# Attention with scores and V products in groups of four units instead of two

## The edit

Groups hold two, two, and from then on four units, and the V products are those of the one group in front. Ten buffers of exponentials are used in turn: six in P and four in the half of X that held the normed input of the projections. In layer 1, the last four units take the first four buffers again, the load of the next tile of X (into that half) moves from before the attention to its last group of scores, and it waits for the last unit that uses such a buffer. The sum of squares of the last chain of queries moves ahead of the scores of the third group. The first load of feed-forward weights waits for the first output projection of the last stage.

```diff
--- before.py
+++ after.py
@@ -177,9 +177,25 @@
 RING = 6
 
 
-def order_of(layer, t):
-
-    return 2, 2
+def groups_of(n):
+
+    u = UNITS[n]
+    return [u[0:2], u[2:4]] + [u[a:a + 4] for a in range(4, len(u), 4)]
+
+
+def rings(tab):
+
+
+
+    had = {}
+    for row_ in tab:
+        for j, x in enumerate(row_):
+            x.buf = (j if x.n % 2 == 0 or j < len(row_) - 4 else j - 8) % (RING + 4)
+            x.had = had.get(x.buf)
+            had[x.buf] = x
+
+
+rings(UNITS)
 
 
 CHAINS = (("Q0", "K", "Q1", "Q2", "Q3"), ("K", "Q0", "Q1", "Q2", "Q3"))
@@ -231,25 +247,23 @@
                     limit[0] = 192
             else:
                 yield what, n, 0, next(use)
-        if layer and t + 1 < NT:
-            yield "load", t + 1, 0, None
         if n == 2 * NT - 1:
             yield "lxf", 0, 0, None
-        u = UNITS[n]
-        size, lag = order_of(layer, t)
-        groups = [u[a:a + size] for a in range(0, len(u), size)]
+        groups, lag = groups_of(n), 1
         for i in range(len(groups) + lag):
             sums = list(groups[i - 1]) if 0 < i <= len(groups) else []
+            if i == 2:
+                yield "ss", n, 4, None
             for x in groups[i] if i < len(groups) else []:
                 yield "S", n, x, next(use)
                 if sums:
                     yield "ac", n, sums.pop(0), None
             for x in sums:
                 yield "ac", n, x, None
-            if i == 2:
-                yield "ss", n, 4, None
             for x in groups[i - lag] if i >= lag else []:
                 yield "PV", n, x, None
+            if i == len(groups) - 1 and layer and t + 1 < NT:
+                yield "load", t + 1, 0, None
             if i == 1:
                 yield "ss", n, 3, None
 
@@ -447,7 +461,9 @@
 
 def p_of(k, x):
 
-    return k.P[:, (x.i % RING) * 1024:(x.i % RING) * 1024 + 1024]
+    if x.buf >= RING:
+        return k.X[(x.n // 2 + 1) % 2][:, (x.buf - RING) * 1024:(x.buf - RING) * 1024 + 1024]
+    return k.P[:, x.buf * 1024:x.buf * 1024 + 1024]
 
 
 def x_pair(k, buf, j):
@@ -488,7 +504,10 @@
     what, n, i, u = ev
     if what == "load":
         if n:
-            wait_full(e, k, USE[("proj", 2 * n - 1, 4)])
+
+            x = [x for x in UNITS[2 * n - 1] if x.buf >= RING][-1]
+            e.wait_ge(m["pv"], x.i + 1)
+            e.wait_ge(m["acc"], x.nacc)
         for j in range(4):
             e.dma_start(out=x_pair(k, n % 2, j), in_=k.xL[n, :, j * 1024:(j + 1) * 1024]
                         ).then_inc(m["xl%d" % j], 16)
@@ -874,9 +893,9 @@
         e.activation(k.rn[:, :], k.lq[:, :], AF.Exp, bias=0.0, scale=-0.5).then_inc(m["rn"], 1)
     if what == "S":
         wait_full(e, k, u)
-        if i.i >= RING:
-            e.wait_ge(m["pv"], i.i - RING + 1)
-            e.wait_ge(m["acc"], UNIT_ROW[i.i - RING].nacc)
+        if i.had is not None:
+            e.wait_ge(m["pv"], i.had.i + 1)
+            e.wait_ge(m["acc"], i.had.nacc)
         if n and layer == 0 and i.opens and i.p == 0:
             e.wait_ge(m["sst"], 64 * t)
         e.activation(queries(p_of(k, i), i), queries(slot(k, u), i), AF.Exp,
@@ -987,7 +1006,7 @@
     if what == "lgu":
         s = 16 * n + i
         if s == 0:
-            wait_full(e, k, USE[("proj", 2 * NT - 1, 4)])
+            wait_full(e, k, USE[("wo", 2 * NT - 1, 0)])
             e.wait_ge(m["wst0"], 16 * 32)
             e.wait_ge(m["wst1"], 16 * 32)
         if s >= 4:
```

## The computation

```python
xn = layernorm(x)
def layer(x, w, mask):
    h = rmsnorm(x, w)
    q, k, v = heads(h)                  # 16 query heads, 4 key and value heads of 64
    q, k = qk_norm(rope(q)), qk_norm(rope(k))
    p = softmax(where(mask, q @ k.T / 8, -1e30))
    return x + merge(p @ v) @ wo
s = layer(layer(xn, norm1_w, causal), norm2_w, causal_and_window_256)
g = silu(ffn(xn))
out = x + s * g
```

## Baseline

| what | value |
| --- | --- |
| median of 3 runs | 2708.88 us (2684.78 to 2996.08) |
| profiled execution: time, span | 2685.38 us, 2683.9 us |
| TensorE busy, matmul | 2598.7 us, 97% |
| TensorE busy, weight load | 1155.6 us, 43% |
| VectorE busy | 1701.8 us, 63% |
| ScalarE busy | 869.8 us, 32% |
| chain that ended last | TensorE 83%, VectorE 6% |
| scores (L611), V products (L631) | 374.0 us, 359.6 us |

### Its profile

How to read it: one execution, slowest core, us unless ns; L and a number is a source line. 1 busy time by engine, 2 the same in 40 slices (tenths; PEclk the granted TensorE clock), 3 DMA queues, 4 the chain that set the end, 5 groups by cost and what they waited for, 6 DMA issues and landing times.

```text
span 2683.9 us, 32154 instructions; the slowest of 8 cores (2672.5 to 2683.9 us)
## 1 busy us (share of the span) xinstructions
PE 2598.7 (97%) x10176; PEld 1155.6 (43%) x10176; DVE 1701.8 (63%) x1984; ACT 869.8 (32%) x1031; POOL 44.9 (2%) x85
## 2 busy tenths in 40 slices
PE   6999999999999999999999999999999899999997
PEld 3445444334554433345444333354444344444443
DVE  4654664783485488655755888556456876766663
ACT  2431431451152155412513555214223221311300
POOL 0000000000000000000000000000000001000001
PEclk8999999999999999999999999999999999999999
DMA  5435635424444432266255222453142224334134
GB/s 187 126 105 173 179 94 172 126 87 149 150 133 156 144 116 73 89 180 172 90 176 159 85 79 88 119 170 124 63 157 71 95 63 157 118 99 137 56 110 149
DMA packets 96610, 333.91 MB, mean 124 GB/s; under 512 B 14400, under 2 KB 27328, under 8 KB 83648
## 3 DMA queue, kind: packets, MB, share of 16 engines
q1 hardware_dynamic: 83904, 289.46, 35.5%
q0 software_dynamic: 11536, 41.95, 4.5%
q10 hardware_dynamic: 1008, 0.47, 0.1%
HBM read 273.10 MB, written 37.75 MB: 116 GB/s over the span
## 4 chain that ended last, share of the span: by engine, by line
PE 83%; DVE 6%; DVEq 4%; DMA 2%; issue 2%; ACT 1%; SPq 0%; POOL 0%; ACTq 0%; POOLq 0%
PE ps L565 20%; PE ps L648 17%; PE ps L1042 14%; PE ps L611 12%; PE ps L631 11%; PE ps L1064 3%; PE ps L586 3%; PE ps L639 2%; DMA sF<-s_scr 2%; DVE prod L1186 2%; DVEq L1188 1%; PE ps L598 1%; DVE acc_t L766 1%; DVEq L1207 1%; PE ps L572 1%
## 5 line engine op out<-in xcount | busy, mean ns | idle before, releaser
L565 PE MATMUL ps<-X,wring 128*128 128x512 f32 x1280 | 561.9, 598 | 8.8 <-ACT X L842 8.8
L1042 PE MATMUL ps<-z,gu 128*128 128x512 f16 x2048 | 451.1, 383 | 8.2 <-DVE gt L1175 8.1
L882 ACT ACTIVATE P<-ps,consts 128x1024 f32<-128x1024 f32 (+1 forms) x448 | 399.1, 944 | 175.4 <-PE ps L611 141.6
L648 PE MATMUL ps<-QA,wring 128*128 128x512 f32 x1024 | 445.0, 596 | 0.0
L611 PE MATMUL ps<-QA,K 64*128 64x512 f32 (+3 forms) x1984 | 374.0, 498 | 11.7 <-ACT P L882 11.7
L565 PEld LDWEIGHTS ps<-X,wring 128*128 128x128 f32 x1280 | 244.6, 192 | 318.6 <-issue 318.6
L631 PE MATMUL ps<-P,V 128*64 128x512 f32 (+3 forms) x1984 | 359.6, 488 | 4.6 <-DVE QA L777 2.7
L1042 PEld LDWEIGHTS ps<-z,gu 128*128 128x128 fp8e4 x2048 | 201.8, 99 | 257.8 <-issue 22.9
L766 DVE TENSOR_TENSOR acc_t<-acc_t,P 128x1024 f32<-128x1024 f32 (+2 forms) x320 | 303.3, 948 | 12.6 <-DVE acc_t L766 0.9
L648 PEld LDWEIGHTS ps<-QA,wring 128*128 128x128 f32 x1024 | 194.9, 191 | 250.2 <-issue 250.2
L611 PEld LDWEIGHTS ps<-QA,K 64*128 64x128 f32 x1984 | 168.6, 186 | 227.8 <-issue 217.6
(11 more groups left out here) (128 smaller groups left out, 1775.4 us busy)
## 6 DMA issues: line engine op xcount, KB each, us to landing
wring<-wsl SPq DMA_DIRECT2D x80, 1024.0 KB, 8.3
wf<-wgu SPq DMA_DIRECT2D x128, 512.0 KB, 4.7
wf<-wdn SPq DMA_DIRECT2D x64, 512.0 KB, 4.7
gu<-qgu SPq DMA_DIRECT2D x64, 512.0 KB, 3.8
QA<-rot SPq DMA_DIRECT2D x256, 64.0 KB, 2.0
dnw<-qdn SPq DMA_DIRECT2D x16, 1024.0 KB, 5.9
X<-xL SPq DMA_DIRECT2D x16, 512.0 KB, 11.8
xn_scr<-X POOLq DMA_DIRECT2D x16, 512.0 KB, 4.8
```

Source lines behind the costliest of these rows:

```text
L565: mm = e.matmul(bank(k, u, b), ws[:, kc * 256 + b * 128:kc * 256 + b * 128 + 128], wx[:, kc * TW:(kc + 1) * TW], start=kc == 0, stop=kc == ...
L648: mm = e.matmul(bank(k, u, b), ws[:, kc * 256 + b * 128:kc * 256 + b * 128 + 128], k.QA[:, kc * TW:(kc + 1) * TW], start=kc == 0, stop=kc ...
L882: e.activation(queries(p_of(k, i), i), queries(slot(k, u), i), AF.Exp, bias=c_[:, 0:1], scale=0.125).then_inc(m["free%d" % (u % 3)], 1)
L1042: mm = e.matmul(bank(k, u, b), k.gu[:, o:o + 128], z[:, kc * TW:(kc + 1) * TW], start=kc == 0, stop=kc == NC - 1)
```

## On the chip

Run time went up by 2.8%.

The change made the kernel slower: 2777.69 us in the median (2749.84 to 3032.75), against 2684.53 us in the six runs of before that stand beside it; the ratio is 1.0283, with a 95% interval of 1.0205 to 1.0362. The profiled execution took 2780.28 us, its span is 2778.8 us.

The account below looks back on a forecast made before the run. TensorE, 97% busy, was taken to set the time. 35 us saved on switches, against some 12 us at masked starts and perhaps 9 us in layer 1, netted about 20 us below 2685 us: 2666 us, range 2640 to 2705 us.

Parts of the forecast that it names:

- A switch between scores and V products costs 0.18 us, and 192 fewer are worth 35 us: Attention on TensorE: the first weight load after a switch is not hidden; 144 fewer switches in layer 0, 48 in layer 1.
- All of these lie on the path: Attention of both layers: all 192 saved switches, 35 us, were claimed to lie on the path that sets the time.
- Five masked starts cost some 12 us: Stage starts: scores and two sums (about 2.6 us) that filled the wait for VectorE's mask will now follow it.
- The steady part of layer 1 may give back its 9 us because VectorE is busy: Middle of layer 1's attention: VectorE is nearly as busy as TensorE, so the 9 us gain there may be lost.
- The strongest way to slower: the fourth score waits a whole exponential of 944 ns in 112 groups, 105 us: Rival, groups of four: three score slots make the fourth unit wait; about 2755 us; slower by over 2% had chance 0.04.
- The late load of X lands under the output projection: After attention: the later load of X is covered by the output projection, which runs long enough; no cost was put on it.

## Looking back

### Why the prediction was wrong

It said 2666 us and was wrong in its sign: the kernel took 2777.69 us. The main cause of the outcome is that TensorE runs dry where the attention of each of the eight stages starts, and to a smaller part where it ends, since the V products now stand one group behind the scores instead of two, and that its clock is cut to half after such a wait. With the order of before put back at the start alone, the attention stages fell by 39.9 us of the 67.0 that they had grown by; with the end alone put back by about 20; with both by 46.8, and the kernel to 2705.38 us.

- *A switch between scores and V products costs 0.18 us, and 192 fewer are worth 35 us.* The mechanism was right, the size about twice too large: 18.2 us of TensorE's work went, reckoned at full clock. Four whole units in a row take 7.24 us instead of 7.58, which is 0.17 us a switch. In the steady part of layer 1, where a wait for a slot breaks the scores, a pair's scores and V products took 5.71 us of work instead of 5.79, 0.04 us a switch; no run shows why it is so little. The Trainium skill says on the page "TensorEngine Tiling (Array Packing)", under "Key Properties", that changing the tiling mode drains TensorE; the trace of whole units agrees, with those 0.17 us.
- *All of these lie on the path.* That holds for the work, but the argument took the middle of a long stage for the whole. The stage with 128 units lost 1.8 us, each of the five with 32 units 8 to 13.
- *Five masked starts cost some 12 us.* This is the step that failed. It priced the work that had filled the wait (2.6 us a stage), as though the wait were of the same length and its end of no consequence. Even that work was read too small: in layer 1 of tile 2 the third group of scores and the two sums kept TensorE busy for 3.9 us. Putting the start back gave 39.9 us, 36.4 of them in the five stages that it had priced at 12: over all eight starts 26.5 us less idling, and 36.9 us less at half clock, worth 13.7. In layer 1 of tile 2 the idling in front of the first V product went from 0.89 to 5.50 us.
- *What was not in the sum at all.* First the clock: with useless matmuls in the long waits the time at half clock in the stages went from 64.1 us to none, and the stages, with more to do, fell by 20.6 us. The Trainium skill warns on the page "TensorE: Matmul & The Clock Gate", under "HAM oscillation — how this bites in real kernels", that idle gaps put the clock back and the next burst starts cold; the trace agrees: V products that took 1.73 us took 3.25 behind the idle stretch. Second the end: with four units in the last group, and their V products behind, the last sum waits 6.2 us for additions in each of the three long stages (before 2.7 to 3.6), and TensorE waits 2.6 to 3.0 us for the merged queries in each short one (before up to 1.0).
- *The steady part of layer 1 may give back its 9 us because VectorE is busy.* It gave back more than that: a pair takes 6.98 us there, 6.75 before, so a gain of 0.36 (two switches of 0.18) became a loss of 0.23. By the trace the reason was another: TensorE waits there for exponentials, since the scores have three slots and short units are scored faster than the exponentials clear them.
- *The strongest way to slower: the fourth score waits a whole exponential of 944 ns in 112 groups, 105 us.* It named a real wait and a far too large size: 69 waits of up to 1.4 us, most of 0.3 to 0.5, 32.3 us in all where before had 11.7 (and the event list has 104 groups of four). That the kernel came out near its 2755 us is luck: 46.8 of the 67.0 us lay at the starts and ends, which this rival does not name. Moving the sum of a pair, which also takes a slot, ahead of the V products gave no gain (a ratio of 1.0273 against 1.0283).
- *The late load of X lands under the output projection.* That held. The span outside the attention stages did not grow (64.6 us in all, 67.0 in the stages).

With both ends put back, 20 us stay above the kernel before. In that kernel idle time is still 60.2 us against 28.6, 24.7 us of the stages are at half clock, and 16.0 us of work are saved. The idle time lies in the waits for slots and, at the ends of the long stages, in masks that stand behind additions on VectorE. That the slots and VectorE's order are all of it is read from the traces and was not tried by a run that removes both.

### What to carry to other kernels

A change to the order in the middle of a pipeline is also a change to how it fills and drains, and that price is paid once per stage: count the stages, and write down for the first and the last group of each what the busiest engine does until its input is there. How many units are scored ahead at the start is another quantity than the size of a group, and can be kept while the size grows. Where such a wait leaves the matmul engine idle for some microseconds, price the work behind it at half clock too.

### What the runs showed of the hardware

A short idle stretch was followed by the half clock too: at the end of layer 1, tile 2, TensorE idled 2.63 us, and the V products behind it took 4.22 us for what takes about 2.8 elsewhere in that stage:

```profile
1364.98 2.81 PE L650 MATMUL ps<-P,V 128*64 128x256 f32 x24
...
1378.26 4.22 PE L650 MATMUL ps<-P,V 128*64 128x256 f32 x24 [2.63 <-DVE QA L796]
```

Useless matmuls in the waits made the eight attention stages 20.6 us shorter, 0.7% of the kernel's time.
